# Router, attention set-up and the sorted last network reordered in an eight-stage graph kernel

### Which function is being tuned?

```python
# graph attention, n = layernorm(x), adj > 0 are the links
hf = n @ W                                   # (1354, 128), layer 2: + b
e  = leaky_relu(hf_i @ a_src + (hf_i @ a_dst).T)
p  = softmax(where(adj > 0, e, -9e15)); y_i = p @ hf_i

# network with two of eight experts, t = layernorm(x)
probs  = softmax(t @ Wr + br); w, e = top_k(probs, 2); w = w / w.sum()
y      = sum_k w_k * (act(t @ W1[e_k] + b1[e_k]) @ W2[e_k] + b2[e_k])
```

### What was edited?

It has three parts.

1. Router (f0, f1, f2): the first of equal gates is found with one scan in place of a copy, seven (or three) additions and a comparison; the gates are turned into three row groups of one bank, which the biases use one group at a time; turn, bias products and bias additions stand between the experts instead of before the first one. In f1 the softmax's exponential comes earlier on ScalarE.
2. Attention (g1, g2): the weights of the node and neighbour terms are multiplied with `w` inside the normalisation stage, and the terms are made from `nf`; `hf` is gone. The neighbour term is kept once, and the scale is applied in the reduction.
3. Last network (f3): gathers and scatters alternate, a scatter seven tiles behind its gather; list matrices in bfloat16; fewer idle products before the counts and four more after the list; the registers with the experts' numbers are loaded one per tile; half of the read-back is issued from ScalarE.

```diff
-def first_of_equals(chain, nc, eq, count, experts):
-    chain.link(nc.vector.tensor_copy(count, eq))
-    for e in range(1, experts):
-        chain.link(nc.vector.tensor_tensor(count[:, :, e:e + 1], count[:, :, e:e + 1],
-                                           count[:, :, e - 1:e], ALU.add))
-    chain.link(nc.vector.tensor_scalar(count, count, 1.0, None, ALU.is_equal))
-    chain.link(nc.vector.tensor_tensor(eq, eq, count, ALU.mult))
+def first_of_equals(chain, nc, eq, count, gate):
+    def flat(x):
+        return x.rearrange("p t e -> p (t e)")
+    chain.link(nc.vector.tensor_tensor_scan(flat(count), flat(gate), flat(eq), 0.0, ALU.mult, ALU.add))
+    chain.link(nc.vector.scalar_tensor_tensor(out=eq, in0=count, scalar=1.0, in1=eq, op0=ALU.is_equal, op1=ALU.mult))
...
 # ffn_stage, TensorE
                 router.logits(pe)
                 hidden(0)
                 hidden(1)
-                router.turn(pe)
-                router.biases(pe)
                 for e in range(experts):
                     output(e)
+                    if e == 0:
+                        router.turn(pe)
+                    elif e <= 3:
+                        router.biases(pe, e - 1)
                     if e + 2 < experts:
                         hidden(e + 2)
...
 # deep_ffn_stage, TensorE
-                    if e == 0:
-                        router.turn(pe)
-                        router.biases(pe)
                     if e >= 1:
                         layer3(e - 1)
+                    if e == 1:
+                        router.turn(pe)
+                    elif 2 <= e <= 4:
+                        router.biases(pe, e - 2)
...
 # deep_ffn_stage, ScalarE
+                    if (layer, e) == (1, 0):
+                        router.softmax(act)
                     if (layer, e) == (1, 1):
-                        router.exponentials(act)
-                    if (layer, e) == (2, 0):
+                        router.exponential(act)
+                    if (layer, e) == (2, 1):
                         router.keep(act)
...
 # row_attention: new, run by the normalisation stage after its idle products and after ScalarE's root
+        def side_products(pe):
+            pe.wait_ge(loaded, 16 * len(loads))
+            for i in range(heads):
+                rows = slice(i * dh, (i + 1) * dh)
+                nc.tensor.matmul(core.ps[:, 3 + i, 0:P], wt[rows, :], sides[rows, heads:heads + P], start=True,
+                                 stop=True).then_inc(sides_made, 1)
+            mm = nc.tensor.matmul(core.ps[:, 7, 0:heads], wt[:], sides[:, 0:heads], start=True, stop=True)
...
+        def side_copies(act):
+            act.wait_ge(sides_made, heads)
+            nc.scalar.activation(dst_w[:], core.ps[:, 3:3 + heads, 0:P],
+                                 ACT.Copy).then_inc(sides_kept, 1)
...
-                for j, (a, c) in enumerate(PCHUNKS):
-                    nc.tensor.matmul(core.ps[:, j, 0:c], w[:], core.nf[:, a:a + c], start=True,
-                                     stop=True).then_inc(made, 1)
...
-                        nc.tensor.matmul(core.ps[:, 3 + u % 4, 0:c], dst_w[rows, :], hf[rows, a:a + c], start=True,
+                        nc.tensor.matmul(core.ps[:, 3 + u % 4, 0:c], dst_w[:, i, :], core.nf[:, a:a + c], start=True,
...
-                        nc.scalar.activation(dst_low[:, i, a:a + c], core.ps[:, 3 + u % 4, 0:c], ACT.Copy,
-                                             scale=bend).then_inc(low_kept, 1)
                         nc.scalar.activation(dst[:, i, a:a + c], core.ps[:, 3 + u % 4, 0:c], ACT.Copy).then_inc(dst_kept, 1)
...
-                    nc.vector.tensor_tensor_reduce(masked[:, k % masked_slots, :], dst_low[:, hd, :], here,
-                                                   1.0, -3e38, ALU.add, ALU.max, row_max[:, k:k + 1]).then_inc(maxed, 1)
+                    nc.vector.tensor_tensor_reduce(masked[:, k % masked_slots, :], dst[:, hd, :], here,
+                                                   bend, -3e38, ALU.add, ALU.max, row_max[:, k:k + 1]).then_inc(maxed, 1)
...
 # routed_ffn_stage, GpSimd
-                for s in range(S):
-                    wait(pool, gathered[s % GATHERS], 16 * (s // GATHERS))
-                    nc.gpsimd.indirect_dma_start(xs[:, s, :], None, n_rows, bass.IndirectOffsetOnAxis(gather_row[:, s:s + 1], 0)
-                                                 ).then_inc(gathered[s % GATHERS], 16)
                 pool.wait_ge(scatter_ready, 1)
-                for s in range(S):
-                    pool.wait_ge(y_kept, s + 1)
-                    nc.gpsimd.indirect_dma_start(y_rows, bass.IndirectOffsetOnAxis(scatter_row[:, s:s + 1], 0), ys[:, s, :],
-                                                 None).then_inc(scattered, 16)
+                for s in range(S + AHEAD):
+                    if s < S:
+                        wait(pool, gathered[s % GATHERS], 16 * (s // GATHERS))
+                        nc.gpsimd.indirect_dma_start(xs[:, s, :], None, n_rows,
+                                                     bass.IndirectOffsetOnAxis(gather_row[:, s:s + 1], 0)
+                                                     ).then_inc(gathered[s % GATHERS], 16)
+                    if s >= AHEAD:
+                        pool.wait_ge(y_kept, s - AHEAD + 1)
+                        nc.gpsimd.indirect_dma_start(y_rows, bass.IndirectOffsetOnAxis(scatter_row[:, s - AHEAD:s - AHEAD + 1], 0),
+                                                     ys[:, s - AHEAD, :], None).then_inc(scattered, 16)
...
 # routed_ffn_stage, TensorE
-                core.idle_products(pe, 5, 0)
+                core.idle_products(pe, 2, 0)
                 pe.wait_ge(chosen_made, 1)
...
                 mm.then_inc(list_made, 1)
+                core.idle_products(pe, 4, 0)
...
 # routed_ffn_stage, VectorE
                 dve.wait_ge(experts_ready, 1)
-                _, expert = nc.values_load_multi_w_load_instructions(expert_i[0:1, :], engines=[mybir.EngineType.DVE],
-                                                                     min_val=0, max_val=E - 1)
                 dve.wait_ge(w_in, 2 * 16 * E)
-                weigh()
+                expert = [expert_of(0)]
                 for s in range(S + 2):
                     if s < S:
                         fetch(s)
+                        if s + 1 < S:
+                            expert.append(expert_of(s + 1))
+                        if s == 0:
+                            weigh()
                         keep_x(s)
```

More of the change, by code:

```diff
@@ L266, in __init__, with rows @@
                                       "comb_turned", "combt_ready", "bias_out", "bias_added")])
-        self.loads = [(self.w[:], wr), (self.bo[:], b_out)]
+        self.loads = [(self.w[:], wr)] + [(self.bo[self.rows(g), :], b_out) for g in range(3)]
         if bias is not None:
             self.loads.append((self.brow[:], bias.partition_broadcast(P)))
+    def rows(self, g):
+        return slice(32 * g, 32 * g + self.cols)
     def load(self, sp):
@@ L278, in logits @@
         for t in range(T):
-            mm = self.nc.tensor.matmul(self.core.ps[:, self.LOGITS, t * self.experts:(t + 1) * self.experts],
+            mm = self.nc.tensor.matmul(self.core.ps[:, self.BANK, t * self.experts:(t + 1) * self.experts],
                                        self.feats[:, t * P:(t + 1) * P], self.w[:], start=True, stop=True)
@@ L287, in turn @@
             for t in range(a, b):
[L288 to L300, removed]
@@ L302, in exponentials, with biases @@
-    def exponentials(self, act):
-        pr, lg2 = self.scratch[5], self.scratch[1]
-        d, e2 = self.stats[2], self.stats[3]
+                mm = self.nc.tensor.matmul(self.core.ps[self.rows(g), self.BANK, (t - a) * P:(t - a + 1) * P],
+                                           self.comb[:, t, 0:self.cols], self.core.ident[:], start=True, stop=True)
+        mm.then_inc(self.turned, 1)
+    def biases(self, pe, g):
+        if g == 0:
+            pe.wait_ge(self.combt_ready, 3)
+        else:
+            pe.wait_ge(self.bias_added, g)
+        a, b = GROUPS[g]
+        for t in range(a, b):
+            cols = slice((t - a) * P, (t - a + 1) * P)
+            mm = self.nc.tensor.matmul(self.core.ps[:, self.BANK, cols], self.combt[self.rows(g), cols],
+                                       self.bo[self.rows(g), :], start=True, stop=True)
+        mm.then_inc(self.biased, 1)
@@ L328, in choose @@
         chain = self.chain = Chain(nc, dve, self.steps)
+        chain.link(nc.vector.memset(self.gate[:], 1.0))
+        chain.mark(nc.vector.memset(self.gate[:, :, 0:1], 0.0))
         dve.wait_ge(self.logits_made, 1)
-        raw = core.ps[:, self.LOGITS, 0:T * experts].rearrange("p (t e) -> p t e", e=experts)
+        raw = core.ps[:, self.BANK, 0:T * experts].rearrange("p (t e) -> p t e", e=experts)
         if self.brow is not None:
@@ L344, in choose @@
```

(41 more changed lines are left out.)

139 lines of the change are left out of this document (72 added, 67 removed).

### What did one profiled run look like?

How to read it: one execution, slowest core, us unless ns; L and a number is a source line. 1 busy time by engine, 2 the same in 40 slices (tenths; PEclk the granted TensorE clock), 3 DMA queues, 4 the chain that set the end, 5 groups by cost and what they waited for, 6 DMA issues and landing times. The chain is left out here.

```text
span 1230.6 us, 19279 instructions
## 1 busy us (share of the span) xinstructions
PE 947.9 (77%) x7208; PEld 714.2 (58%) x7208; DVE 839.7 (68%) x2000; ACT 607.7 (49%) x1052; POOL 58.6 (5%) x62
## 2 busy tenths in 40 slices
PE   5577876647985988666765878989988999977594
PEld 2237735647882756555652456957765666654594
DVE  4778168789867576999946287953367777746364
ACT  3423348651232446788771336754335666652252
POOL 0000000000000000000000000000000000000774
PEclk9899878779996896899896697989998999998797
DMA  1000003325001011111002130020021110005123
GB/s 29 1 0 2 5 1 126 118 91 192 1 5 36 1 50 48 48 48 48 25 5 98 77 121 3 1 70 1 1 85 53 51 56 33 1 2 170 45 53 96
DMA packets 32072, 58.30 MB, mean 47 GB/s; under 512 B 8453, under 2 KB 21578, under 8 KB 31978
## 3 DMA queue, kind: packets, MB, share of 16 engines
q1 hardware_dynamic: 30122, 53.25, 13.2%
q0 software_dynamic: 1856, 3.80, 1.3%
HBM read 53.73 MB, written 3.31 MB: 46 GB/s over the span
## 5 line engine op out<-in xcount | busy, mean ns | idle before, releaser
L63 PE MATMUL psum<-x,ident 128*128 128x512 f32 x158 | 88.9, 726 | 59.9 <-PEq L57 40.2
L915 PE MATMUL psum<-ident,g_probs 128*128 128x128 f32 x605 | 86.4, 297 | 50.2 <-ACT g_probs L1015 47.4
L915 PEld LDWEIGHTS psum<-ident,g_probs 128*128 128x128 f32 x605 | 73.7, 153 | 60.4 <-ACT g_probs L1015 55.1
L63 PEld LDWEIGHTS psum<-x,ident 128*128 128x128 f32 x158 | 36.4, 238 | 105.2 <-issue 105.2
L1054 DVE CUSTOM_DVE_ANT_0 g_masked<-g_dst_low,g_mask 128x1354 f32<-128x1354 f32 x55 | 85.7, 1559 | 14.3 <-ACT g_dst_low L980 14.3
L1060 DVE SCALAR_TENSOR_TENSOR g_masked<-g_dst,g_neg_src,g_masked 128x1354 f32<-128x1354 f32 x55 | 89.4, 1626 | 1.1
L473 DVE SCALAR_TENSOR_TENSOR x<-psum,comb,x 128x128 f32<-128x128 f32 x176 | 48.5, 344 | 58.9 <-PE psum L427 58.9
L1015 ACT ACTIVATE g_probs<-g_masked,g_neg_max 128x1354 f32<-128x1354 f32 x55 | 78.2, 1421 | 13.5 <-DVE g_masked L1060 10.4
L2328 POOL DMA_INDIRECT f_xs<-f_n_rows,f_gather_row x29 | 29.3, 1009 | 1148.5 <-DVE f_gather_row L2499 1139.9
L740 ACT ACTIVATE g_turned_probs<-psum 128x512 f32<-128x512 f32 (+2 forms) x90 | 48.5, 586 | 61.3 <-PE psum L1354 55.1
L452 ACT ACTIVATE f_hid<-psum,f_b1s 128x512 f32<-128x512 f32 (+1 forms) x72 | 44.9, 652 | 64.5 <-PE psum L414 63.0
(11 more groups left out here) (463 smaller groups left out, 1987.9 us busy)
## 6 DMA issues: line engine op xcount, KB each, us to landing
g_adj_t<-in_adj_t SPq DMA_DIRECT2D x22, 704.0 KB, 4.1
g_links<-in_adj SPq DMA_DIRECT2D x22, 704.0 KB, 4.1
t_links<-in_adj SPq DMA_DIRECT2D x11, 704.0 KB, 6.3
f_stock<-in_f_w SPq DMA_DIRECT2D x16, 256.0 KB, 5.4
f_w1s<-in_f_w SPq DMA_DIRECT2D x8, 128.0 KB, 2.6
f_w2s<-in_f_w SPq DMA_DIRECT2D x8, 128.0 KB, 3.0
f_back<-f_y_rows SPq DMA_DIRECT2D x4, 256.0 KB, 3.7
f_n_rows<-n SPq DMA_DIRECT2D x1, 704.0 KB, 7.7
```

Source lines behind the costliest of these rows:

```text
L63: self.nc.tensor.matmul(self.ps[:, bank, :], self.ident[:], self.x[:, 0:4, :].rearrange("p t c -> p (t c)"), start=True, stop=True)
L915: mm = nc.tensor.transpose(core.ps[:, 3 * (k % 2) + j // 4, (j % 4) * P:(j % 4 + 1) * P], probs[:, k % probs_slots, j * P:(j + 1) * P], co ...
```

### How long did it take before?

| | |
|---|---|
| median of 3 runs | 1235.82 us (1230.67 to 1238.33) |
| profiled execution, its own time | 1232.43 us |
| profiled execution, span | 1230.6 us |
| TensorE busy | 947.9 us (77%) |
| VectorE busy | 839.7 us (68%) |
| ScalarE busy | 607.7 us (49%) |
| GpSimd busy | 58.6 us (5%) |
| mean granted clock of TensorE | 0.884 |

### What was expected?

The prediction asked in each changed stage which wait ends last, with GpSimd's issues bounding the last network; 6 + 9 + 2 + 4 + 5 = 26 us off gave 1210 us, 8 times in 10 between 1196 and 1224.

### What happened to the run time?

New time over old: 0.985, so faster.

The kernel with the change takes 1216.55 us (median of 4 runs, 1211.79 to 1219.22), the kernel before 1234.01 us on the same chip (4 runs, 1230.67 to 1238.33). The ratio is 0.985, with a 95% interval of 0.981 to 0.990: 1.5% faster. The profiled execution took 1211.79 us, with a span of 1210.0 us; TensorE was busy for 936.4 us, VectorE for 834.9, ScalarE for 598.5, GpSimd for 61.4, and the mean granted clock of TensorE was 0.908.

A forecast was written before the change was run, and what follows sets the result against it.

The forecast's parts named there:

- First routed network, 6 us off: f0: outputs follow the hidden products at once, without TensorE's 1.74 us wait for gates; 6 us off.
- Deep network, 9 us off: f1: earlier softmax and the tie scan close 6.03 us of TensorE idle time, less half clock adds; 9 us off.
- adds to that: f1: less time at half clock adds to the closed wait, within the 9 us off.
- Second routed network, 2 us: f2: two hidden parts, so gates come earlier against TensorE; 2 us off.
- Attention, 2 us off per layer: g1, g2: a projection round and half of ScalarE's copies go, normalisation held up 1 to 2 us; 2 us off each.
- Last network, 5 us off: f3: GpSimd's gathers and scatters start sooner, their total issue time unchanged; 5 us off.
- Three microseconds from fewer idle products: f3: idle products hold TensorE until 1127.5 us though the choice is final at 1124.0; 3 us.
- One to two microseconds from bfloat16 lists: f3: making the lists in bfloat16 gives 1 to 2 us more.
- keeps that sum: f3: alternating leaves GpSimd's 58 issues at 1.28 us each without a pause, so only their start moves.
- the forecast's strongest rival: f3: GpSimd waits for tiles, low clock, normalisation held up longer; takes all back, 1240 us; slower overall given 0.02.
- 1.28 us per issue: f3: GpSimd issues 58 gathers and scatters from 1140.37 to 1214.87 us, 1.28 us each without a pause.
- Router 17 expected: f0, f1, f2: the router terms of 6, 9 and 2 us off taken together.

The follow-up runs named there:

- sooner gates alone: Kernel before with the scan for ties and f1's softmax exponential one step earlier, turn and biases in their old places: 1230.12 us, ratio 0.997.

### Why was the prediction right, and where it was wrong?

The forecast was 1210 us in a range of 1196 to 1224; the kernel took 1216.55, 17.5 us less than before where 26 were expected. The direction and its main reason hold. **The main cause of the gain is the router's reordering: with it alone, everything else as before, the kernel took 1218.2 us, 15.5 less.** In the deep network TensorE had waited 6.03 us for the gates and then worked at a low clock, 18.5 us of work in 24.5 at a mean granted clock of 0.65; with the router reordered alone as in the whole change, 24.5 of 24.5 us at 1.00. The rest of the gain is the attention's part, 6.7 us alone; the order of gathers and scatters then takes some of it back.

- *First routed network, 6 us off because outputs no longer wait for gates: right.* The first expert's outputs follow the hidden products at once, at full clock. The stage took 64.9 to 68.9 us in three executions of the old code and 61.3 to 62.9 in three of the new, 5.3 us less by the means. Placement did most of it: with new places of turn and biases alone it was 63.3 us, with sooner gates alone 67.0.
- *Deep network, 9 us off for the closed wait and less time at half clock: right mechanism, too small a size.* The stage fell by 12.4 us with the router's part alone. Half clock behind the wait, which the forecast only said "adds to that", weighs as much as the wait: the turn took 2.51 us for 11 products before, 1.37 us for the same 11 when seven idle products filled the wait, and from turn to first outputs it was then 6.4 us less, with no work taken away. (That is one execution; filling the wait didn't change the kernel's median of ten runs, 1234.2 us.) The 16.1 us of the profile after include 3.3 us of logits and hidden products that the change doesn't touch and that ran at the higher clock in that one execution (they ended 17.2 us into the stage, in the kernel before and in five variants 20.6 to 20.8; with the whole change but the order of gathers the stage took 62.5 us). Both halves are needed: with sooner gates alone 2.07 us of waiting stayed and six hidden products still took 4.96 us; with new places alone ScalarE stood 3.24 us at the exponential and TensorE 3.02 us behind it.
- *Second routed network, 2 us: wrong.* The stage took 102.6 to 103.9 us with the old code and 103.2 to 104.3 with the new. Its gates had not been late: TensorE waited 0.97 us there, for ScalarE and not for gates, so nothing was to be had, and the turn is now 22 products in 1.72 us where it was 11 in 1.37. (With sooner gates in the old places the stage took 100.9 us in one execution, but those 1.6 us lie ahead of the turn, with the same 0.97 us of waiting.) The step that failed is that what helps two routed networks helps the third; no row of that stage had been read.
- *Attention, 2 us off per layer, copies gone less a held-up normalisation: right mechanism, sizes off.* The new side products do hold up the normalisation, its first tile by 1.95 us. But what follows is shorter by more: the wait for ScalarE's copy before the first maximum fell from 4.24 to 1.28 us and the first exponential comes 4.8 us sooner. Over all executions the larger layer fell from a mean of 195.5 to 188.6 us and the smaller from 72.2 to 71.2; alone the part gave 6.7 us in total, not 4.
- *Last network, 5 us off by an earlier start of GpSimd's issues at the same pace: wrong, and the main miss.* It had three terms.
  - Three microseconds from fewer idle products: the counts do come 1.48 us after the choice and not 4.19, but in six executions of the old code that gap was 2.6 to 4.2 us. From the choice to the first gather, this term and the next together, it is 14.2 and 13.9 us in two executions of the new code against a mean of 15.9 in six of the old: 1.8 us of the 5.
  - One to two microseconds from bfloat16 lists: none. The comparison and the product that make the lists took 1622 and 822 ns, before 1621 and 823. The Trainium skill, "VectorE: DVE Perf Modes", section "The perf-mode tier table (the rule you actually need)", has an operation on two bfloat16 tensors in SBUF at twice the rate of fp32; section "What auto-detection actually checks" of the same page asks for it that every tensor have step +1 or -1. In both operations here one operand repeats its element (step 0), so the missing gain agrees with that condition; no run gave them an operand without the repeat.
  - Alternation "keeps that sum" of 58 issues: false; this is the step that failed. GpSimd did not wait for tiles, as the forecast's strongest rival had it (0.6 us in all), but the gathers themselves took 1124 ns as a mean in place of 1009, and the stretch 78.5 us in place of 75.8. With gathers first and all else of the change kept, they took 1001 ns and the stretch 75.4 us; the kernel took 1211.8 us, 4.7 less than with alternation (the intervals of the two ratios, 0.978 to 0.985 and 0.981 to 0.990, overlap, so the 3 us of the stretch are the firmer number). So alternation costs some 3 us. (The forecast's 1.28 us per issue took the end of the 57th issue for that of the last, which is 1216.14 us; it was 1.31.)
- *The sum.* Router 17 expected and 15.5 measured, attention 4 and 6.7, last network 5 and minus 4 to minus 5 by the medians (22.2 us for the two parts alone, 17.5 to 18.3 for the whole). The order accounts for 3 of the last; the rest is within the intervals. That the router's 17 came so near 15.5 is partly luck: an overestimate for the second routed network stood against an underestimate for the deep one. And the total stayed in the range because what was taken too high for the last network was partly made up by what was taken too low for the attention.

### What carries over to other kernels?

Price a wait of TensorE by the wait and by the clock of what follows it, and look for who would be waited for next: moving work away and making the result sooner each left a wait of 2 to 3 us here, and only both closed it. Before reordering the issues of an engine that has no pause, check that each issue costs the same beside its new neighbours; a tile that starts sooner brings nothing while the issuing engine is the bound. And take stage lengths from several executions: stages without any change moved by 2 to 4 us here.

### What did the runs show of the hardware?

The gathers did not all grow. Timeline of GpSimd in the kernel after:

```profile
1139.56 1.48 POOL L2337 DMA_INDIRECT f_xs<-f_n_rows,f_gather_row  x1 [0.30 <-issue]
1141.34 0.98 POOL L2342 DMA_INDIRECT f_y_rows<-f_ys,f_scatter_row  x1 [0.30 <-issue]
1142.62 0.99 POOL L2337 DMA_INDIRECT f_xs<-f_n_rows,f_gather_row  x1 [0.30 <-issue]
...
1145.20 1.42 POOL L2337 DMA_INDIRECT f_xs<-f_n_rows,f_gather_row  x1 [0.30 <-issue]
1146.92 0.98 POOL L2342 DMA_INDIRECT f_y_rows<-f_ys,f_scatter_row  x1 [0.30 <-issue]
1148.20 1.38 POOL L2337 DMA_INDIRECT f_xs<-f_n_rows,f_gather_row  x1 [0.30 <-issue]
```

And of VectorE in the same stretch, its copies of the experts' weights:

```profile
1139.51 0.69 DVE L2552 COPY f_tools<-f_stock 128x1028 f32 x1
...
1142.81 0.69 DVE L2552 COPY f_tools<-f_stock 128x1028 f32 x1
...
1145.09 0.69 DVE L2552 COPY f_tools<-f_stock 128x1028 f32 x1
...
1148.06 0.69 DVE L2552 COPY f_tools<-f_stock 128x1028 f32 x1
```

The gathers of 1.38 to 1.48 us are those where a copy had begun 0.05 to 0.14 us before them and ran on beside them for 0.55 to 0.64 us; the gather at 1142.62, with a whole copy inside it, took 0.99 us. In the kernel after ten of 29 gathers are long, 1.21 to 1.48 us. Nine of them follow a copy that had begun 0.05 to 0.30 us before, and each of the nine ends 0.82 to 0.85 us after that copy, as if it had stood still until the copy was done (the tenth, of 1.23 us, has a copy inside it). With gathers first as many gathers meet a copy (28 of 29, in alternation 27), and only one is long:

```profile
1144.92 1.03 POOL L2335 DMA_INDIRECT f_xs<-f_n_rows,f_gather_row  x1 [0.30 <-issue]
1146.25 1.46 POOL L2335 DMA_INDIRECT f_xs<-f_n_rows,f_gather_row  x1 [0.30 <-issue]
1148.02 0.94 POOL L2335 DMA_INDIRECT f_xs<-f_n_rows,f_gather_row  x1 [0.30 <-issue]
```

Here too the long one is a gather that began just after a copy (at 1146.21 us, 0.04 us before it), and it ends 0.81 us after it; two of this kernel's scatters, 0.09 and 0.10 us behind a copy, took 1.43 and 1.42 us. In this kernel the copies come every 1.9 us and the gathers every 1.25 to 1.3, so they seldom meet in that way; in alternation each tile waits for its gather, and the pace of the copies follows that of the gathers, so that they meet again and again. The Trainium skill, "SBUF — State Buffer", section "Who interferes with whom", has a VectorE copy in a two-port mode and GpSimd exclude each other from a shared pair of ports, whichever comes first blocking the other for its whole instruction. The long gathers agree with it. The other direction shows as well, in copies that were in their last tenths of a microsecond when an issue began. This one began 0.68 us before a gather, in the kernel after:

```profile
1121.38 0.89 DVE L2552 COPY f_tools<-f_stock 128x1028 f32 x1
```

```profile
1122.06 1.02 POOL L2337 DMA_INDIRECT f_xs<-f_n_rows,f_gather_row  x1 [0.30 <-issue]
```

Copies that had begun 0.54 to 0.68 us before an issue took 0.73 to 0.89 us there instead of 0.69. But the copy inside the gather at 1142.62 took its 0.69 us and the gather its 0.99, so the exclusion doesn't last for the whole issue. This reading is argued from the rows: no run moved the copies off VectorE, so that they are the reason is not shown by an experiment; what is shown by one is that the order makes the gathers long.
